# Attention and mixture-of-experts layer on one core: one tile's statistics, the order of attention sums and the turn of the second routing weights moved

## What was changed

Four things move; the arithmetic is the same. (1) VectorE adds the output bias to tile 7 and takes its statistics in unit 0, ahead of the queries, where it did so at the end of unit 7; GpSimd's inverse root of tile 7 goes from unit 7 to unit 1. (2) Within a half-unit, VectorE's work on the attention (`softmax_max`, `probT_copy`, `ctx_norm`, `add_attention`) stands ahead of the normalising of the tile finished two half-units earlier. (3) Tile 2 is normalised right after unit 11's product, where it was at the head of unit 12. (4) The second group's routing weights are turned into bank 6 instead of bank 7, half a unit later (half-unit 32, not 31), and no longer wait for the copy of the turned x out of bank 7.

```diff
--- before.py
+++ after.py
@@ -169,7 +169,7 @@
 
         bank = [ctx.enter_context(nc.psum_tensor(f"bank{i}", [P, 512], F32)) for i in range(8)]
         gate_ps, up_ps, down_ps = bank[0], bank[1:3], bank[3:5]
-        turned_ps, value_ps = bank[7], bank[4]
+        turned_ps, value_ps = (bank[7], bank[6]), bank[4]
         att = bank[5:8]
         scores_ps = att[0:2]
         route_ps = (att[2], att[1])
@@ -371,7 +371,7 @@
                 if m == 8:
                     pool.wait_ge(xn1_ready, 1)
                     add_ob(0, 3)
-                if m == 7:
+                if m == 1:
                     make_rstd(7, 8)
                 for t in range(3):
                     if m == steps_at("project", t) // 2:
@@ -407,7 +407,7 @@
 
             def combT_copy(g):
                 act.wait_ge(combT_ps, g + 1)
-                nc.scalar.copy(combT[:, g, :], turned_ps[0:E, :]).then_inc(combT_ready, 1)
+                nc.scalar.copy(combT[:, g, :], turned_ps[g][0:E, :]).then_inc(combT_ready, 1)
 
             def attend_exp(steps):
                 for s in steps:
@@ -715,9 +715,6 @@
                 if m == NCH + 4:
                     finish(0)
                 for i in (2 * m, 2 * m + 1):
-                    for step, n in ATTENTION.get(i - 2, []):
-                        if step == "project":
-                            normalise([n], n)
                     for step, n in ATTENTION.get(i, []):
                         if step == "scores":
                             softmax_max(n)
@@ -727,13 +724,21 @@
                             ctx_norm((2, 5, 6).index(n))
                         if step == "project":
                             add_attention(n)
+                    for step, n in ATTENTION.get(i - 2, []):
+                        if step == "project" and n < 2:
+                            normalise([n], n)
                 if m == 9:
                     normalise([7], 7)
                 if m == LAST:
                     hidden_last()
                     break
                 hidden(m)
+                if m == steps_at("project", 2) // 2:
+                    normalise([2], 2)
                 if m == 0:
+                    dve.wait_ge(ld_x7, 16)
+                    then(add_ob(7, 8))
+                    norm_stats([7], 7)
                     queries()
                 if m == 1:
                     values()
@@ -744,10 +749,6 @@
                     xT_low(1)
                 if m == NCH - 1:
                     route_sub(1)
-                if m == 7:
-                    dve.wait_ge(ld_x7, 16)
-                    then(add_ob(7, 8))
-                    norm_stats([7], 7)
             finish(1)
 
 
@@ -776,10 +777,8 @@
 
             def turn_comb(g):
                 pe.wait_ge(comb_ready, g + 1)
-                if g == 1:
-                    pe.wait_ge(xrT_ready, 1)
                 for i in range(4):
-                    last = nc.tensor.transpose(turned_ps[0:E, i * P:(i + 1) * P], comb[:, g, i, :], ident)
+                    last = nc.tensor.transpose(turned_ps[g][0:E, i * P:(i + 1) * P], comb[:, g, i, :], ident)
                 last.then_inc(combT_ps, 1)
 
             def product(dst, c, cols, g, done):
@@ -995,7 +994,7 @@
 HIGH_AT = {TURN: [], TURN + 1: [TURN - 2], TURN + 2: [TURN - 1], TURN + 3: [TURN], TURN + 4: [TURN + 1, TURN + 2]}
 LOW_AT = HIGH_AT
 
-COMB_AT = [4, 2 * NCH + 3]
+COMB_AT = [4, 2 * NCH + 4]
 EXP_UNIT = 7
 
 SCORES_AT = [7, 8, 8, 9, 10, 10, 11, 12, 12]
```

## The program it belongs to

```python
# attention, each query q sees keys q-64..q of the 77 (queries past them see nothing and get the bias alone)
probs = softmax(rope(q) @ rope(k).T + mask); x = x + (probs @ v) @ o_w.T + o_b      # q from layernorm(x)
# feed-forward, h = layernorm(x)
scores = softmax(h @ gate_w.T); topk_w, topk_i = top_k(scores, 2); topk_w = topk_w / (topk_w.sum() + 1e-20) * 2.5
y = sum_e combine[:, e] * ((silu(h @ w_gate[e]) * (h @ w_up[e])) @ w_down[e])
x = x + y + (silu(h @ sw_gate) * (h @ sw_up)) @ sw_down
```

## Baseline

| what | value |
|---|---|
| device time, median of 3 runs | 104.52 us (104.4 to 104.96) |
| profiled execution, own time | 104.39 us |
| its span, first to last instruction | 102.6 us |
| TensorE (PE) busy | 86.4 us, 84% |
| VectorE (DVE) busy | 77.9 us, 76% |
| GpSimd (POOL) busy | 61.4 us, 60% |
| ScalarE (ACT) busy | 52.6 us, 51% |
| VectorE's wait ahead of the queries (L559) in unit 0 | 0.84 us |
| granted clock of TensorE, mean | 1.000 |
| chain that ended last | PE 61%, DVE 13%, ACT 12%, DMA 6%, issue 4% |

### One profiled run, no edit

How to read it: one execution, slowest core, us unless ns; L and a number is a source line. 1 busy time by engine, 2 the same in 40 slices (tenths; PEclk the granted TensorE clock), 3 DMA queues, 4 the chain that set the end, 5 groups by cost and what they waited for, 6 DMA issues and landing times.

```text
span 102.6 us, 1413 instructions
## 1 busy us (share of the span) xinstructions
PE 86.4 (84%) x417; PEld 66.5 (65%) x417; DVE 77.9 (76%) x171; ACT 52.6 (51%) x101; POOL 61.4 (60%) x59
## 2 busy tenths in 40 slices
PE   0003999999789999969999997959999999999970
PEld 0003798766466578958877675838888888887840
DVE  1069949699999979496799999997574767986950
ACT  0501439288405499924525356695554448656700
POOL 0048476999819482148999867800059888598500
PEclk9999999999999999999999999999999999999999
DMA  2799894004993000000000000000399500000002
GB/s 46 211 390 382 342 414 174 8 6 73 382 390 84 0 0 3 0 0 0 0 6 0 3 0 0 0 0 6 96 402 346 187 0 0 0 0 0 0 0 102
DMA packets 4199, 10.40 MB, mean 101 GB/s; under 512 B 592, under 2 KB 2128, under 8 KB 3936
## 3 DMA queue, kind: packets, MB, share of 16 engines
q1 hardware_dynamic: 3472, 9.34, 26.0%
q10 hardware_dynamic: 720, 0.98, 2.8%
HBM read 9.76 MB, written 0.56 MB: 101 GB/s over the span
## 4 chain that ended last, share of the span: by engine, by line
PE 61%; DVE 13%; ACT 12%; DMA 6%; issue 4%; ACTq 1%; DVEq 0%
PE bank L826 11%; PE bank L787 9%; PE bank L789 9%; PE bank L788 9%; DMA xr<-x_tiles 6%; PE bank L833 5%; DVE hid_lo L650 3%; ACT L427 3%; ACT near L418 2%; ACT hid_hi L434 2%; PE bank L866 2%; PE bank L919 2%; ACT sg L427 2%; DVE xn L504 2%; PE bank L760 1%
## 5 line engine op out<-in xcount | busy, mean ns | idle before, releaser
L345 POOL TENSOR_TENSOR hid<-raw,spread 128x512 f32<-128x512 f32 x22 | 34.1, 1556 | 17.5 <-DVE raw L643 17.0
L427 ACT ACTIVATE sg<-bank 128x512 f32<-128x512 f32 (+1 forms) x28 | 16.8, 598 | 27.2 <-PE bank L789 27.0
L787 PE MATMUL bank<-xT_hi,w_hi 128*128 128x512 f32 (+1 forms) x55 | 23.8, 434 | 0.1
L650 DVE TENSOR_TENSOR hid_lo<-hid,hid_hi 128x512 fp32r<-128x512 f32 (+1 forms) x27 | 21.9, 815 | 1.8 <-ACT hid_hi L434 1.8
L789 PE MATMUL bank<-xT_hi,w_lo 128*128 128x512 f32 (+1 forms) x55 | 21.9, 399 | 0.0
L788 PE MATMUL bank<-xT_lo,w_hi 128*128 128x512 f32 (+1 forms) x55 | 21.9, 398 | 0.0
L643 DVE TENSOR_TENSOR raw<-sg,bank 128x512 f32<-128x512 f32 x22 | 15.0, 683 | 7.1 <-ACT sg L427 5.7
L319 POOL TENSOR_TENSOR w_lo<-w,w_hi 128x384 fp32r<-128x384 f32 x13 | 14.0, 1087 | 7.3 <-ACT w_hi L394 7.3
L434 ACT CAST hid_hi<-hid 128x512 fp32r<-128x512 f32 (+1 forms) x27 | 16.5, 615 | 0.0
L787 PEld LDWEIGHTS bank<-xT_hi,w_hi 128*128 128x128 f32 (+1 forms) x55 | 10.5, 191 | 3.2 <-issue 0.8
L789 PEld LDWEIGHTS bank<-xT_hi,w_lo 128*128 128x128 f32 (+1 forms) x55 | 10.4, 188 | 2.7
(11 more groups left out here) (128 smaller groups left out, 132.9 us busy)
## 6 DMA issues: line engine op xcount, KB each, us to landing
spread<-comb_rows SPq DMA_DIRECT2D x2, 1024.0 KB, 8.3
w<-wall SPq DMA_DIRECT2D x2, 768.0 KB, 11.6
spread<-comb_rows SPq DMA_DIRECT2D x2, 768.0 KB, 5.2
spread<-comb_rows SPq DMA_DIRECT2D x4, 256.0 KB, 3.7
w<-wall SPq DMA_DIRECT2D x1, 576.0 KB, 10.5
outT<-xrT SPq DMA_DIRECT2D x4, 128.0 KB, 3.3
c_sb<-c SPq DMA_DIRECT2D x1, 486.5 KB, 7.7
w<-wall SPq DMA_DIRECT2D x1, 384.0 KB, 8.8
```

Of the source, the lines that this page charges most:

```text
L345: nc.gpsimd.tensor_tensor(hid[:, m % 4, :], raw[:, m % RAW, :], spread[:, min(c - NSH, E), :], ALU.mult).then_inc(scaled, 1)
L427: nc.scalar.activation(sg[0:wc, m % 3, :], gate_bank(m)[0:wc, :], ACT.Silu).then_inc(silu_done, 1)
L650: nc.vector.tensor_tensor(hid_lo[0:wc, m % 4, :], hid[0:wc, m % 4, :], hid_hi[0:wc, m % 4, :].bitcast(F32), ALU.subtract).then_inc(lo_done, 1)
L787: nc.tensor.matmul(dst, wh, xT_hi[:, g, :], start=True, stop=False)
```

## Expected

The prediction took TensorE to carry the end from 46 us on, but for three stalls. Its terms, 0.7 + 0.3 + 1.1 - 0.2 = 1.9 us, took 104.52 to 102.6 us, range 101.8 to 103.7.

## Measured

Faster: a run takes 2.6% less time than it did.

The changed kernel takes 101.81 us (median of 4, 101.69 to 101.97) against 104.48 us (104.4 to 104.96) of the kernel before on the same chip: a ratio of 0.9737, 95% interval 0.9704 to 0.9769, 2.67 us less. Its profiled execution, the slowest of the four, took 101.97 us with a span of 100.2 us, 2.4 us less than before.

The account below looks back on a forecast made before the run.

Parts of the forecast that it names:

- First term: TensorE's wait at 46.20 for the copy of turned probabilities: moving tile 7's sum and statistics to unit 0 saves 0.7 us.
- Middle term: TensorE's wait of 0.70 us at 62.32 for tile 2's normalising: worth 0.6, most returns as a new wait, 0.3 counted.
- is full there: VectorE around tile 2's normalising at 62.32: claimed to have no room, so only 0.3 us is counted.
- the forecast wait: Ahead of the logits: they need the low part, done at 64.0, so most of 0.6 us comes back.
- Last term: TensorE's wait of 1.14 us at 69.33 for ScalarE's copy: other bank and products ahead of the turn save 1.1.
- I expect their broadcast in time: Second group's routing weights: they leave about a microsecond earlier than before, so no wait for their broadcast was charged.
- the price: Unit 0: GpSimd holds up VectorE's tile-7 work, on the path through the scores; 0.2 us charged.

## Afterwards

### Why the prediction was right in direction and too small

Forecast were 102.6 us, 101.8 to 103.7; measured were 101.81 against 104.48 us, a ratio of 0.9737, which makes 101.77 us of the forecast's 104.52: just under the range. The forecast took 1.9 us off, the change took 2.67. Most of what was missing lies in one term, the middle one: 0.3 us forecast, 0.92 measured.

**Main cause of the gain.** From 46 us on TensorE bounds the kernel, and the change shortens its three waits there: ahead of a context product of the attention (probabilities times values), within the four turns of the second group's x, and ahead of the turn of the routing weights. Measured from start to start in the two traces, the stages with these waits (from the first turn of probabilities to that product, from the turns of x to the logits, from the logits to the last product) became 0.73, 0.92 and 1.16 us shorter, 2.81 together; 0.38 net came back before them, which leaves the 2.4 us of the two spans. Each part run alone gave its own share: moving the statistics 0.72 in its stage, the order of VectorE's work 0.92, the later turn 1.29.

**First term, the statistics of tile 7: right.** The forecast was 0.7 us, from a wait of 0.82 for a copy that stood behind 0.74 us of statistics. It is 0.73. The wait is not gone, though: the loads of that product's weights waited 1.06 us before and 0.32 after.

**Middle term: the step that failed.** The prediction took the wait of TensorE for tile 2's normalising, 0.70 us, and gave most of it back because VectorE "is full there" and the logits would wait for the low part of x: 0.3 us. It is 0.92, in the whole change and with the order alone, and no wait for the low part came. Two things were wrong in it.

The gap was read from the idle column. Before the change three turns started at 61.13 and the next product at 62.41, 1.28 us later:

```profile
...
61.13 0.49 PE L760 MATMUL bank<-c_sb,xn 128*128 128x128 f32 x3
62.32 0.33 PE L760 MATMUL bank<-c_sb,xn 128*128 128x128 f32 x1 [0.70 <-DVE xn L504]
62.41 0.48 PE L787 MATMUL bank<-xT_hi,w_hi 128*128 128x512 f32 x1
...
```

Without the wait, after the change, four turns take 0.35 (60.80 to 61.15). So 0.93 us stood there, and 0.70 was what the row called idle.

And "full" was read from rows that were waiting inside. These are VectorE's normalising of tiles 0, 1 and 2 (L504) and its attention sum of tile 2 (L623) in the kernel before and, in the second fence, after the change:

```profile
...
54.05 1.31 DVE L504 TENSOR_SCALAR xn<-xr,mv,rstd 128x128 f32<-128x128 f32 x1
...
57.71 1.32 DVE L504 TENSOR_SCALAR xn<-xr,mv,rstd 128x128 f32<-128x128 f32 x1
58.96 0.34 DVE L623 SCALAR_TENSOR_TENSOR xr<-bank,c_sb,xr 64x128 f32<-64x128 f32 x1
...
60.98 1.29 DVE L504 TENSOR_SCALAR xn<-xr,mv,rstd 128x128 f32<-128x128 f32 x1
...
```

```profile
...
54.19 0.83 DVE L504 TENSOR_SCALAR xn<-xr,mv,rstd 128x128 f32<-128x128 f32 x1
...
57.30 0.34 DVE L623 SCALAR_TENSOR_TENSOR xr<-bank,c_sb,xr 64x128 f32<-64x128 f32 x1 [0.32 <-PE bank L935]
...
58.10 0.32 DVE L504 TENSOR_SCALAR xn<-xr,mv,rstd 128x128 f32<-128x128 f32 x1
...
59.19 1.30 DVE L504 TENSOR_SCALAR xn<-xr,mv,rstd 128x128 f32<-128x128 f32 x1 [0.17 <-POOL rstd L315]
...
```

GpSimd at that time, in the kernel before and, in the second fence, ahead of the last two rows after the change:

```profile
...
53.66 1.61 POOL L345 TENSOR_TENSOR hid<-raw,spread 128x512 f32<-128x512 f32 x1
...
57.51 1.44 POOL L345 TENSOR_TENSOR hid<-raw,spread 128x512 f32<-128x512 f32 x1
...
60.77 1.42 POOL L345 TENSOR_TENSOR hid<-raw,spread 128x512 f32<-128x512 f32 x1
...
```

```profile
...
56.71 1.42 POOL L345 TENSOR_TENSOR hid<-raw,spread 128x512 f32<-128x512 f32 x1
...
59.12 1.29 POOL L345 TENSOR_TENSOR hid<-raw,spread 128x512 f32<-128x512 f32 x1
...
```

Each long row before ends within 0.1 us of the end of a GpSimd scaling that had started ahead of it (54.05 + 1.31 = 55.36 against 53.66 + 1.61 = 55.27, and so on); the same work took 0.32 us at 58.10, where the scaling of 56.71 was ending. Before, tile 2's attention sum stood behind such a row and came at 58.96; now it stands ahead of it and comes at 57.30. The three rows took 3.92 us before and 2.45 after. 0.49 of the 1.47 us between them turned into waits, and VectorE came from the first attention sum to the low part of x in 11.81 us, where it had taken 12.65. The page "SBUF — State Buffer" of the Trainium skill, section "SBUF: two separate sides", says that VectorE, in some of its operations, and GpSimd share a pair of ports as an exclusive lock: the one that starts first holds it for its whole instruction. These rows agree, in each of which GpSimd had started first; no run shows the ports themselves. With the attention sums put back behind the normalising, and all else as changed, tile 1's row was 1.32 us again and the stage to the logits took 3.45 us against 2.20, with a wait for the fourth turn (0.56) and one for the low part (0.24): the forecast wait exists, and the order is what removes it. Tile 2's own new place, in which the prediction saw the gain, is worth nothing beside it: without it the stage took 2.19 us. How much of the 0.92 comes of the shorter rows and how much of the earlier sum, no run tells apart.

**Last term, the turn of the routing weights: right in size, wrong in its reason.** The forecast was 1.1 us from the idle column; the gap from start to start is 1.3 us and the turn moved alone gave 1.29. The prediction credited the other bank first. With the old bank and the old wait, but half a unit later, the stage from the logits to the last product took 33.57 us against 33.50: the up and down product ahead of the turn cover the copy. The other bank at the old place was not run; there TensorE was free at 68.02, and VectorE had the routing weights only at 68.69, so 0.67 us of waiting would have stayed and about 0.6 of the 1.3 us would have been won (an estimate from these rows).

The whole change got 1.16 of the 1.29. GpSimd starts the second group's scaling 0.92 us earlier than before (74.75 against 75.67), but TensorE is 2.63 us ahead (68.53 against 71.16 for the gate product of the first expert). GpSimd waits for the broadcast of the routing weights, twice, and then does six scalings without a pause (the second row has the first two of them):

```profile
...
74.75 1.29 POOL L345 TENSOR_TENSOR hid<-raw,spread 128x512 f32<-128x512 f32 x1 [9.50 <-DMA spread<-comb_rows]
...
76.57 3.00 POOL L345 TENSOR_TENSOR hid<-raw,spread 128x512 f32<-128x512 f32 x2 [0.53 <-DMA spread<-comb_rows]
...
```

At 83.12 a down product's weights waited for the low part that follows from it:

```profile
...
83.12 0.19 PEld L832 LDWEIGHTS bank<-hid_lo,w_hi 128*128 128x128 f32 x1 [0.31 <-DVE hid_lo L650]
...
```

The traces with the later turn bear this out: the later the first scaling comes after that gate product, the less is won in this stage. With the turn alone it comes after 6.04 us and 1.29 is won, without tile 2's new place 6.09 and 1.26, in the whole change 6.22 and 1.16, with the old bank 6.27 and 1.09. So the 0.07 us between the old bank and the new goes with this delay. "I expect their broadcast in time" was not quite so: it cost 0.13 us, and there is no slack left.

**Unit 0: the price was there, at another place.** The forecast charged 0.2 us for a collision of tile 7's sum with GpSimd. VectorE waited 0.34 us for the query products behind that work, so in this trace the sum itself cost nothing. But the first turn of probabilities came at 39.38 us, against 39.00 before and 39.03 with the order changed alone: 0.35 to 0.38 us. With the statistics moved alone it came at 39.73. In the trace the low part of unit 0's product at 24.37 took 1.18 us, where with the order alone it took 0.68; GpSimd's weight splitting ran 0.64 us later there (23.99 against 23.35), behind the moved root. That the root does this is not shown, and two things speak against it as the only cause: with the turn alone, where no root stands in unit 1, the row took 1.55 us, and with the root moved, but the row about 0.6 us later, it took 0.70 (in the two kernels that undo a part of the new order). No run moved the root alone, and what decides the length of this row stays open.

The sum with what was measured: 0.73 + 0.92 + 1.16 - 0.38 = 2.43 us, the difference of the spans.

### What to carry to other kernels

Measure a wait from start to start against the same rows without it, and not by the idle column: the two waits taken off whole here were about 0.2 us larger than their idle times, and the 0.32 us left of the third do not show in that column. Before an engine is called full, look for rows of one operation that take several times their shortest duration, and ask which other engine's row ends with them: putting short operations ahead of such rows won 0.92 us here, more than moving 0.74 us of work away (0.73). And where a wait is for a copy, try first to issue work that is ready ahead of it; the separate buffer bought nothing here.

### What was not expected of the hardware

TensorE's pace nearly doubles once, at a moment that differs from trace to trace. Up to then products of 512 columns start 0.43 us apart (512 columns in 0.43 us is the level of 1.2 GHz), afterwards 0.23 us apart (the level of 2.4 GHz); the granted clock reads 1.00 in both stretches (12 to 20 us and 20 to 100 us of the kernel before and after), so that column does not show it. TensorE had been working since 9 us. In the kernel before the pace had changed by 18.1 us, in the changed one within the query product at 18.18, in the two kernels with a part of the new order undone only at about 20 us, and in those with the turn moved alone and with the same bank already at 12.4 to 12.9 us, though TensorE's instructions up to there are the same in all of them. From the first turn of x to the last query product it took 6.76 to 10.11 us in the eight traces. The page "TensorE: Matmul & The Clock Gate" of the Trainium skill, section "What's actually happening", says that the moment of the rise differs between runs of one kernel, by 500 ns to either side. The traces agree that it differs, but they lie up to 8 us apart.

What that costs depends on the work beside it. With the early rise the kernel that leaves unit 0 alone (only the turn moved) reached the first turn of probabilities at 36.61 us, while the one with tile 7's work in unit 0 (the whole change with the old bank) reached it at 39.33, with TensorE waiting 1.11 us at 22.58 for VectorE's product: the query sum took 1.96 us there beside GpSimd's key product, against 0.75 in the other. Its start had been 0.55 us later too. So the statistics in unit 0 give back 0.35 us (in the whole change) to 0.73 us (moved alone) where the pace changes late and, by these two single traces, about 2.2 us where it changes early. That is more than the 0.73 us they win; a kernel with the new order and the later turn, but tile 7's statistics left where they were, was not run.
